# Attention: two heads summed in one strip of 32 PSUM rows, with values padded by zeros, and an output projection over 256 rows instead of 512

## The chip, the cores and the metric

The kernel runs on 1 core of one Trainium2 chip. The metric is the device time of one execution in microseconds; lower is better. The engines named below are TensorE (PE; its weight loads are listed as PEld), VectorE (DVE), ScalarE (ACT), GpSimd (POOL) and SyncE (SP), which here issues most transfers.

## The reference, cut to what matters

Input x has 8 batches of 256 tokens of 256 features. Four layers follow one another, each added to x: attention, a mixture-of-experts layer, a gated delta-rule layer, and the mixture layer again. Only attention is changed. With 16 heads of 16 features each:

```python
q = _split_heads(x @ Wq.T + bq)          # x is layer-normed here
k = _split_heads(x @ Wk.T + bk)
v = _split_heads(x @ Wv.T + bv)
scores = jnp.einsum('bhqd,bhkd->bhqk', q, k) * SM_SCALE
attn = jax.nn.softmax(scores, axis=-1)
out = jnp.einsum('bhqk,bhkd->bhqd', attn, v)
out = out.transpose(0, 2, 1, 3).reshape(B, S, E)
return out @ Wo.T + bo
```

Everything is float32.

## The kernel before, in words

The engines run separate programs, ordered by semaphores that are written out by hand. Attention goes through the 8 batches one after the other; batches 1 to 6 are a loop on every engine. In a batch the 16 heads form four groups G = 0 to 3 of four heads, j = 0 to 3.

In one group, PE multiplies q by k (`scores_pe`, L428) for the four heads into four PSUM banks. DVE takes the row maxima (`top_dve`, L534), ACT the exponentials and their sums (`exp_act`, L623), DVE the reciprocals of the sums (`sums_dve`, L540), and POOL scales the probabilities (`scale_pool`, L682). PE turns the probabilities (`turn_probs_pe`, L445), DVE copies three of the four turned heads out of PSUM and ACT the fourth (`probs_dve` L546, `probs_act` L631), and PE multiplies them by the values (`values_pe`, L461).

`values_pe` runs eight matmuls for a group: 2 blocks of keys times 4 heads. The stationary operand is 128 keys by the 16 columns of one head. Head j of a group writes PSUM rows 32j to 32j+15 of bank 6; groups with even G write the first 256 columns of that bank, groups with odd G the other 256. The upper 16 rows of each strip of 32 stay zero from a memset at the start (L589). After two groups ACT copies the bank, 512 columns, to `oT` (`o_act`, L636).

`out_pe` (L474) projects: for each of 2 blocks of tokens it accumulates over `QB` = 4 blocks of 128 rows, so 512 rows of which half are zero, with the rows of Wo padded by zeros in the same way on the host (`padded`). Each float32 matmul other than a transpose stands as two matmul instructions in the trace, so L474 has 16 of them for one batch. DVE adds the result to x (`attn_x_dve`, L552). Where x of that batch is complete, PE turns the normed x of the next batch (`prep_turn`, L361).

PE works one group ahead of itself. In group G of batch a its program is: scores of G; values of G-2 (or of the batch before); turn heads 0 and 1 of G-1; one insert; turn head 2; one more insert; turn head 3. The inserts are the projections: the second half of q and k at G = 0 (L403); the values' first and second half at G = 1 (`v_pe`, L415); the output projection of the batch before, then `prep_turn`, at G = 2; q and k of the next batch at G = 3. The last batch's output projection runs alone at the end of attention.

DVE's program in group G = 2 is: reciprocal of head 3 of the group before; maxima of heads 0 and 1; a copy; maximum of head 2; a copy; reciprocal; maximum of head 3; `attn_x_dve`; reciprocal; a copy; reciprocal. `v_dve` (L529) adds the bias to the values and writes them to SBUF; it stands twice in group 1, and the second `v_pe` waits for the first `v_dve`, since both halves use the same PSUM bank.

At the start SP issues the loads in this order: the first two tiles of x, nine constants, eight arrays of the attention weights (Wo last, 512 KB), then the other 14 tiles of x and the weights of the later layers. DVE waits for all of x and the attention weights before it clears bank 6.

Of the kernel before, what the change touches and what calls it, by code (L numbers as in the profile page):

```python
# [19 lines left out]
ACT = mybir.ActivationFunctionType  # L20
AX = mybir.AxisListType

P = 128
NBATCH = 8
T = 256
# [5 lines left out]

HEADS, HD = 16, 16
HP = 32
QB = HEADS * HP // P
HB = P // HD
SM_SCALE = 0.5

# [31 lines left out]
def build(nc, io, stages=4):  # L69
    ctx = ExitStack()  # L70
    with ctx:
# [44 lines left out]
        def carve(n, where="arena"):  # L116
            a = used[where]
            used[where] = a + n
            t = arena if where == "arena" else small
            assert used[where] <= (ARENA if where == "arena" else 840), used  # L120
            return t[:, a:a + n]

        def view(ap, pattern, **k):
            return ap.rearrange(pattern, **k)
# [21 lines left out]
        after_attn_weights = used["arena"]  # L146
        qm = view(carve(KD * 2 * T), "p (b a n) -> p b a n", b=KD, a=2)
        kT = view(carve(KD * T), "p (b n) -> p b n", b=KD)
        v = view(carve(TT * D), "p (t n) -> p t n", t=TT)
        probs = view(carve(8 * TT * T), "p (s t n) -> p s t n", s=8, t=TT)  # L150
        probsT = view(carve(8 * TT * T), "p (s t n) -> p s t n", s=8, t=TT)
        oT = view(carve(QB * T), "p (k n) -> p k n", k=QB)
# [67 lines left out]
        def bank(n, pattern=None, **k):  # L220
            return banks[n][:, :] if pattern is None else banks[n][:, :].rearrange(pattern, **k)
# [227 lines left out]
        def values_pe(pe, a, G):  # L449

            Q = GROUPS * a + G
            pe.wait_ge(pt_dve, 3 * Q + 3)
            pe.wait_ge(pt_act, Q + 1)
            if G % 2 == 0:
                at_least(pe, o_sb, 2 * a + G // 2)
                pe.wait_ge(v_sb, 2 * a + G // 2 + 1)
            o = bank(OBANK, "p (g n) -> p g n", g=2)
            for kt in range(TT):
                for j in range(4):
                    h = head_of(G, j)  # L460
                    ins = nc.tensor.matmul(o[HP * j:HP * j + HD, G % 2, :], v[:, kt, h * HD:(h + 1) * HD],  # L461
                                           probsT[:, 4 * (G % 2) + j, kt, :], start=(kt == 0), stop=(kt == TT - 1))
            ins.then_inc(pv_done, 1)

        def out_pe(pe, a, tail):
# [59 lines left out]
        def v_dve(dve, a, half):  # L525
            dve.wait_ge(v_ps, 2 * a + half + 1)
            b = bank(FBANK)[:, 0:TT * P].rearrange("p (t n) -> p t n", t=TT)
            cols = slice(half * P, (half + 1) * P)
            nc.vector.tensor_tensor(v[:, :, cols], b, bv[:, cols].unsqueeze(1).to_broadcast([P, TT, P]), ALU.add)\  # L529
                .then_inc(v_sb, 1)  # L530

        def top_dve(dve, a, G, j):
            dve.wait_ge(s_ps, HEADS * a + 4 * G + j + 1)
# [52 lines left out]
                    prep_apply(dve, a + 1, prep)  # L586

        def attn_all_dve(dve, steps):
            nc.vector.memset(bank(OBANK), 0.0)  # L589
            for half in range(KD):  # L590
                ins = nc.vector.tensor_tensor(bqm[:, half, :], qmask[:, :], bq[:, half:half + 1].to_broadcast([P, 2]), ALU.mult)
            ins.then_inc(bank_clear, 1)
            prep_norm(dve, steps, 0, 0)
            attn_dve(dve, steps, 0, False, True, 1)
            start = steps.n
            with dve.Fori(1, NBATCH - 1) as a:
                steps.turn(start + STEPS_ATTN * (a - 1))
                attn_dve(dve, steps, a, True, True, a + 1)
            assert steps.n == STEPS_ATTN, steps.n
            last = NBATCH - 1  # L600
            steps.turn(start + STEPS_ATTN * (last - 1))
            attn_dve(dve, steps, last, True, False, None)
            sums_dve(dve, last, GROUPS - 1, 3)
            for j in range(3):
                probs_dve(dve, last, GROUPS - 1, j)
            attn_x_dve(dve, last)
# [26 lines left out]

        def o_act(act, a, half):
            act.wait_ge(pv_done, GROUPS * a + 2 * (half + 1))
            nc.scalar.activation(oT[:, 2 * half:2 * half + 2, :], bank(OBANK, "p (g n) -> p g n", g=2), ACT.Copy)\  # L636
                .then_inc(o_sb, 1)

        def attn_act(act, a, prev, nxt, prep):
# [1561 lines left out]
def laid_out(inp):  # L2201

    def g(n):
        return np.asarray(inp[n])

    def by_rows(w):

        return np.ascontiguousarray(w.reshape(KD, P, -1).transpose(1, 0, 2))

    def padded(w):  # L2210

        out = np.zeros((QB, 4, HP, w.shape[1]), w.dtype)
        heads = w.reshape(QB // 2, 4, 2, HD, -1)
        out[:, :, :HD] = heads.transpose(0, 2, 1, 3, 4).reshape(QB, 4, HD, -1)
        return out.reshape(HEADS * HP, -1)

    def spread(v):
        return np.ascontiguousarray(np.broadcast_to(v, (P, v.shape[-1])))

    a = "L0_attn_a_"  # L2220
    b = "L0_attn_b_"
    f = "L0_ffn_"
    r = {"x": np.ascontiguousarray(g(a + "x").reshape(NBATCH * T, D))}
    for n, key in (("wq", "Wq"), ("wk", "Wk"), ("wv", "Wv")):
        r[n] = by_rows(g(a + key).T)
    r["wo"] = np.ascontiguousarray(padded(g(a + "Wo").T).reshape(QB, P, D).transpose(1, 0, 2))
    for n in ("bq", "bk"):
        r[n] = np.ascontiguousarray(g(a + n).reshape(KD, P).T)
    r["bv"], r["bo"] = spread(g(a + "bv")), spread(g(a + "bo"))
    r["wgu"] = by_rows(np.concatenate([g(f + "w_gate"), g(f + "w_up")], 2).transpose(1, 0, 2).reshape(D, E * 2 * HID)).reshape(P, -1)  # L2230
    r["wsg"] = by_rows(np.concatenate([g(f + "shw_gate"), g(f + "shw_up")], 1))
    wd = np.zeros((2, P, E, D), np.float32)
    wd.reshape(2 * P, E, D)[:HID] = g(f + "w_down").transpose(1, 0, 2)
    r["wde"] = np.ascontiguousarray(wd.transpose(1, 0, 2, 3)).reshape(P, -1)
    sd = np.zeros((len(SBLK) * P, D), np.float32)
    sd[:HSH] = g(f + "shw_down")
    r["wsd"] = np.ascontiguousarray(sd.reshape(len(SBLK), P, D).transpose(1, 0, 2))
    r["wr"] = by_rows(np.concatenate([g(f + "gate_w"), g(f + "shgate_w")[None]], 0).T)
    wz = by_rows(g(b + "w_qkvz").T).reshape(P, KD, NK, GROUP, P)
    r["wqkv"] = np.ascontiguousarray(wz[:, :, :, 0:4]).reshape(P, KD, -1)  # L2240
    r["wzz"] = np.ascontiguousarray(wz[:, :, :, 4:6]).reshape(P, KD, -1)
    ba = g(b + "w_ba").reshape(NK, 2, R, D).transpose(1, 0, 2, 3).reshape(2 * NV, D)
    r["wba"] = by_rows(ba.T)
    r["wout"] = np.ascontiguousarray(g(b + "w_out").T.reshape(NV, P, D).transpose(1, 0, 2))
    cw = g(b + "conv_w")
    r["convw"] = np.ascontiguousarray(np.concatenate([
        cw[:NK * P].reshape(NK, 1, P, TAPS), cw[NK * P:2 * NK * P].reshape(NK, 1, P, TAPS),
        cw[2 * NK * P:].reshape(NK, R, P, TAPS)], 1).transpose(2, 0, 1, 3))
    r["dt_bias"], r["A_log"] = spread(g(b + "dt_bias")), spread(g(b + "A_log"))
    r["normw"] = np.ascontiguousarray(g(b + "norm_weight")[:, None])  # L2250
    r.update(consts())
    return r
# [15 lines left out]
```

## Time and profile before

| | us |
|---|---|
| median of 3 runs | 2024.67 |
| range of the 3 runs | 2023.11 to 2031.83 |
| the profiled execution | 2030.42 |
| its span, first to last instruction | 2028.6 |
| PE busy (share of the span) | 1739.5 (86%) |
| DVE busy | 1309.2 (65%) |
| ACT busy | 918.3 (45%) |
| POOL busy | 918.5 (45%) |

A span is the time from the first to the last instruction of the execution. Busy shares are averages over four layers with different limits. Attention takes the stretch from about 20 to 320 us of the span; the rest belongs to the other three layers. A chain of waits is followed back from the last instruction to whatever released each step.

### The profile page before, as it was taken

Reading aid. Unit: us, or ns where it says so; the run is one execution under the profiler, and the core shown is the slowest. Engines: PE = TensorE matmul, PEld = TensorE weight load, DVE = VectorE, ACT = ScalarE, POOL = GpSimd, SP = SyncE. Lnnn points to the kernel's source line nnn. Section 1 sums busy time; section 2 is a strip of 40 time slices with the busy share of each in tenths; the row PEclk is TensorE's granted clock in tenths of the full one; section 3 lists DMA queues with packets and bytes.
Section 4 is the critical chain, followed back from the end, with each engine's and each line's share of the span. In section 5 each row is a group of like instructions: output and inputs, shape, how many; then the busy total and the mean of one; then the engine's idle time right before and its main releaser. Section 6 shows DMA issues by size and latency. Waiting matters only on the chain.

```text
span 2028.6 us, 37420 instructions
## 1 busy us (share of the span) xinstructions
PE 1739.5 (86%) x10964; PEld 1456.6 (72%) x10964; DVE 1309.2 (65%) x3843; ACT 918.3 (45%) x3071; POOL 918.5 (45%) x2063
## 2 busy tenths in 40 slices
PE   3778887999557999999998999999999997789990
PEld 2556566867335888888887888888878886678770
DVE  3676774322586888788887888878878863433222
ACT  2665662133334555546555456555555542211330
POOL 1544551600645654673574465456556544106006
PEclk9998997999777999999999999999999998869995
DMA  9200000223310111111111121111211121302224
GB/s 332 115 0 0 0 1 1 85 87 102 95 23 13 30 43 43 35 32 41 34 40 44 27 50 31 43 35 35 48 25 40 43 44 30 131 1 107 81 94 129
DMA packets 153895, 111.11 MB, mean 55 GB/s; under 512 B 109808, under 2 KB 139632, under 8 KB 152944
## 3 DMA queue, kind: packets, MB, share of 16 engines
q1 hardware_dynamic: 147568, 92.14, 16.0%
q0 software_dynamic: 6144, 16.79, 2.5%
q8 instruction: 84, 1.38, 0.3%
q14 instruction: 99, 0.81, 0.1%
HBM read 79.78 MB, written 34.21 MB: 56 GB/s over the span
## 4 chain that ended last, share of the span: by engine, by line
PE 73%; DVE 12%; issue 5%; POOL 4%; ACT 3%; DMA 2%; SPq 1%; DVEq 0%; POOLq 0%; ACTq 0%
PE bank L1240 9%; PE bank L1697 5%; PE bank L1406 5%; PE bank L922 5%; PE bank L866 4%; PE bank L945 3%; PE bank L1621 3%; PE bank L1578 3%; PE bank L1338 3%; PE bank L1453 3%; PE bank L1475 2%; PE bank L893 2%; POOL arena L1083 2%; PE bank L428 2%; PE bank L445 2%
## 5 line engine op out<-in xcount | busy, mean ns | idle before, releaser
L1264 DVE SCALAR_TENSOR_TENSOR arena<-bank,convw,arena 128x255 f32<-128x255 f32 (+2 forms) x768 | 327.9, 476 | 19.3 <-ACT arena L1254 10.3
L1240 PE MATMUL bank<-xT,big 128*128 128x256 f32 x1024 | 251.0, 391 | 3.1 <-issue 2.0
L1524 POOL TENSOR_TENSOR arena<-arena 128x126 f32<-128x126 f32 (+22 forms) x496 | 178.0, 359 | 128.2 <-DMA arena<-in_eye 92.9
L1240 PEld LDWEIGHTS bank<-xT,big 128*128 128x128 f32 x1024 | 194.5, 197 | 28.8 <-issue 2.4
L1526 POOL TENSOR_TENSOR arena<-arena 128x126 f32<-128x126 f32 (+22 forms) x496 | 184.4, 372 | 38.9
L682 POOL TENSOR_TENSOR arena<-arena,rsums 128x512 f32<-128x512 f32 x128 | 130.0, 1040 | 144.3 <-DVE rsums L540 144.3
L1254 ACT ACTIVATE arena<-bank,convw 128x256 f32<-128x256 f32 x256 | 105.6, 468 | 177.9 <-PE bank L1240 177.7
L1670 POOL TENSOR_TENSOR arena<-arena,small 128x1024 f32<-128x1024 f32 x32 | 60.7, 1898 | 276.6 <-DVE small L1662 275.6
L1083 POOL DMA_INDIRECT arena<-ys_rows,posi x64 | 61.5, 961 | 247.2 <-DMA ys_rows<-arena 228.3
L623 ACT ACTIVATE arena<-bank,negmax 128x256 f32<-128x256 f32 x256 | 118.4, 477 | 74.9 <-DVE negmax L534 71.6
L1406 PE MATMUL bank<-big,xT 128*128 128x256 f32 x512 | 126.1, 389 | 0.0
L1697 PE MATMUL bank<-wout,arena 128*128 128x256 f32 x512 | 124.7, 388 | 0.0
L966 DVE TENSOR_TENSOR arena<-arena,bank 128x176 f32<-128x176 f32 x78 | 26.4, 338 | 146.2 <-ACT arena L960 146.2
L1372 DVE SCALAR_TENSOR_TENSOR arena<-bank,small,arena 128x256 f32<-128x256 f32 x256 | 106.0, 476 | 14.6 <-PE bank L1338 12.0
L534 DVE TENSOR_REDUCE negmax<-bank 128x2 f32<-128x512 f32 x128 | 84.4, 681 | 47.0 <-PE bank L428 47.0
L1077 POOL DMA_INDIRECT xs_rows<-arena,posi x64 | 62.1, 971 | 103.9 <-DVE posi L834 85.0
L1697 PEld LDWEIGHTS bank<-wout,arena 128*128 128x128 f32 x512 | 94.9, 195 | 11.2 <-ACT arena L1684 0.3
L1406 PEld LDWEIGHTS bank<-big,xT 128*128 128x128 f32 x512 | 92.2, 190 | 12.8
L445 PE MATMUL bank<-ident,arena 128*128 128x128 f32 x512 | 78.0, 294 | 20.4 <-DVE arena L546 20.3
L1348 DVE TENSOR_TENSOR_SCAN arena<-bank,ident 128x128 f32<-128x128 f32 x256 | 87.5, 404 | 10.9 <-PE bank L1329 9.1
L1635 DVE TENSOR_TENSOR arena<-bank,arena 128x256 f32<-128x256 f32 x64 | 27.1, 424 | 99.0 <-PE bank L1697 84.3
L445 PEld LDWEIGHTS bank<-ident,arena 128*128 128x128 f32 x512 | 62.4, 151 | 39.8 <-DVE arena L546 16.6
(286 smaller groups left out, 4380.2 us busy)
## 6 DMA issues: line engine op xcount, KB each, us to landing
wout<-in_wout SPq DMA_DIRECT2D x32, 512.0 KB, 4.1
arena<-xs_rows SPq DMA_DIRECT2D x26, 384.0 KB, 3.3
ys_rows<-arena SPq DMA_DIRECT2D x78, 128.0 KB, 1.7
arena<-u_blocks SPq DMA_DIRECT2D x32, 256.0 KB, 3.9
xs_rows<-in_zero SPq DMA_DIRECT2D x1, 4992.0 KB, 35.8
arena<-in_wde SPq DMA_DIRECT2D x2, 2048.0 KB, 16.9
big<-in_wqkv SPq DMA_DIRECT2D x1, 4096.0 KB, 18.5
u_blocks<-arena SPq DMA_DIRECT2D x128, 32.0 KB, 1.6
```

The lines of the kernel that those rows point to most:

```text
L445: ins = nc.tensor.transpose(b[:, kt, t * P:(t + 1) * P], probs[:, 4 * (G % 2) + j, t, kt * P:(kt + 1) * P], ident[:, :])
L623: ins = nc.scalar.activation(probs[:, 4 * (G % 2) + j, t, :], b[:, t, :], ACT.Exp, bias=negmax[:, j, t:t + 1], accum_out=sums[:, j, t:t + 1])
L682: nc.gpsimd.tensor_tensor(probs[:, slot, :, :], probs[:, slot, :, :], rsums[:, slot, :].unsqueeze(2).to_broadcast([P, TT, T]), ALU.mult).t ...
L1083: nc.gpsimd.indirect_dma_start(yg[:, i, c, :], None, ys_dram[:, :], bass.IndirectOffsetOnAxis(posi[:, c, i:i + 1], 0))\
L1240: ins = nc.tensor.matmul(b[:, j, :], wqkv[:, k, w0 + j * P:w0 + (j + 1) * P], xT2[:, par, k, :], start=(k == 0), stop=(k == KD - 1))
L1254: ins = nc.scalar.activation(y[:, j, :], b[:, j, :], ACT.Copy, scale=convw[:, 2 * p + s, 2 * e + j, TAPS - 1:TAPS])
L1264: ins = nc.vector.scalar_tensor_tensor(y[:, j, back:], b[:, j, 0:T - back], convw[:, 2 * p + s, 2 * e + j, TAPS - 1 - back:TAPS - back], y ...
L1372: nc.vector.scalar_tensor_tensor(UP[:, n, 2 * c + h, :, :], b[:, c, :, :], nbs[:, s, c, h:h + 1], DT[:, 2 * c + h, :].unsqueeze(1).to_broa ...
L1406: ins = nc.tensor.matmul(b[:, c, :], src[:, k, c * P:(c + 1) * P], wzz[:, k, 2 * n * P:2 * (n + 1) * P], start=(k == 0), stop=(k == KD - 1))
L1524: psteps.link(nc.gpsimd.tensor_tensor(t, Yb[:, 0:nt, k:k + 1].to_broadcast([P, nt, w]), Ub[:, k, k + 1:].unsqueeze(1).to_broadcast([P, nt, ...
L1526: ins = nc.gpsimd.tensor_tensor(Yb[:, 0:nt, k + 1:], Yb[:, 0:nt, k + 1:], t, ALU.add)
L1697: ins = nc.tensor.matmul(b[:, t, :], xnT[:, s, h, t * P:(t + 1) * P], wout[:, pv % 2, R * s + h, :], start=(pv == 0 and s == 0 and h == 0 ...
```

## The change

Values are stored with 32 columns for each head: an even head has its 16 features in columns 0 to 15 and zeros in 16 to 31, an odd head the other way round. The zeros are written once, by a memset of the whole of `v` at the start, which stands in the place of the memset of bank 6. `values_pe` uses 32 stationary columns and writes all 32 rows of a strip. The groups G and G+1 (G even) write the same 256 columns of the bank: only the first matmul of the even group starts the sum anew, and the odd group's matmuls add to it. As a pair of groups holds heads 2j and 2j+1 in strip j, the 128 rows are then the 128 features of half the heads in their own order, without zeros. So `oT` and Wo have two blocks of 128 rows in place of four (`QB` is 2), ACT copies 256 columns after two groups instead of 512, the output projection accumulates over 2 blocks, and Wo goes to the chip unpadded (256 KB). `v_dve` writes with two additions, one for the even heads and one for the odd, each of 128 elements a partition in runs of 16.

```diff
-QB = HEADS * HP // P
+QB = HEADS * HD // P
@@
-        v = view(carve(TT * D), "p (t n) -> p t n", t=TT)
+        v = view(carve(TT * 2 * D), "p (t h n) -> p t h n", t=TT, h=HEADS)
@@ values_pe
-            o = bank(OBANK, "p (g n) -> p g n", g=2)
+            o = bank(OBANK)[:, 0:T]
             for kt in range(TT):
                 for j in range(4):
                     h = head_of(G, j)
-                    ins = nc.tensor.matmul(o[HP * j:HP * j + HD, G % 2, :], v[:, kt, h * HD:(h + 1) * HD],
-                                           probsT[:, 4 * (G % 2) + j, kt, :], start=(kt == 0), stop=(kt == TT - 1))
+                    ins = nc.tensor.matmul(o[HP * j:HP * j + HP, :], v[:, kt, h, :], probsT[:, 4 * (G % 2) + j, kt, :],
+                                           start=(kt == 0 and G % 2 == 0), stop=(kt == TT - 1 and G % 2 == 1), skip_group_check=True)
@@ v_dve
-            cols = slice(half * P, (half + 1) * P)
-            nc.vector.tensor_tensor(v[:, :, cols], b, bv[:, cols].unsqueeze(1).to_broadcast([P, TT, P]), ALU.add)\
-                .then_inc(v_sb, 1)
+            heads, cols = slice(half * HEADS // 2, (half + 1) * HEADS // 2), slice(half * P, (half + 1) * P)
+            for e in range(2):
+                ins = nc.vector.tensor_tensor(v[:, :, heads, :].rearrange("p t (i e) n -> p t i e n", e=2)[:, :, :, e, e * HD:(e + 1) * HD],
+                                              b.rearrange("p t (i e n) -> p t i e n", e=2, n=HD)[:, :, :, e, :],
+                                              bv[:, cols].rearrange("p (i e n) -> p i e n", e=2, n=HD)[:, :, e, :]
+                                              .unsqueeze(1).to_broadcast([P, TT, HEADS // 4, HD]), ALU.add)
+            ins.then_inc(v_sb, 1)
@@ attn_all_dve
-            nc.vector.memset(bank(OBANK), 0.0)
+            nc.vector.memset(v.rearrange("p t h n -> p (t h n)"), 0.0)
@@ o_act
-            nc.scalar.activation(oT[:, 2 * half:2 * half + 2, :], bank(OBANK, "p (g n) -> p g n", g=2), ACT.Copy)\
+            nc.scalar.activation(oT[:, half, :], bank(OBANK)[:, 0:T], ACT.Copy)\
                 .then_inc(o_sb, 1)
@@ laid_out
-    r["wo"] = np.ascontiguousarray(padded(g(a + "Wo").T).reshape(QB, P, D).transpose(1, 0, 2))
+    r["wo"] = by_rows(g(a + "Wo").T)
```

## Rows read from the trace of the kernel before

**Rows 1.** The page: its first line, with the span of the profiled execution.

```profile
span 2028.6 us, 37420 instructions
```

**Rows 2.** Chain of waits, us 193 to 213: start us, us, engine, tile, line.

```profile
195.77 3.47 PE bank L474 x16
...
199.39 0.70 DVE x L552
...
200.31 0.65 PE bank L361 x4
...
201.40 1.08 PE bank L428 x16
202.47 0.99 PE bank L461 x16
```

**Rows 3.** Instructions in time, DVE: start us, us, line, shapes [idle before <-releaser].

```profile
197.25 0.67 DVE L534 TENSOR_REDUCE negmax<-bank 128x2 f32<-128x512 f32 x1
199.39 0.69 DVE L552 TENSOR_TENSOR x<-bank,x 128x512 f32 x1 [1.47 <-PE bank L474]
```

**Rows 4.** Instructions in time, ACT: the last exponential of group 2.

```profile
198.78 0.20 ACT L623 ACTIVATION_READ_ACCUMULATOR arena<-bank,negmax 128x1 f32 x1
```

**Rows 5.** Waits, us 25 to 325: who waited for whom, total us, times, longest.

```profile
DVE x L552 <- PE bank L474: 15.9, 8, 6.2
...
PE bank L415 <- DVE arena L529: 10.8, 8, 1.5
```

**Rows 6.** Instructions in time, us 301 to 320: group 2 of the last batch, then the tail.

```profile
301.35 0.20 ACT L623 ACTIVATION_READ_ACCUMULATOR arena<-bank,negmax 128x1 f32 x1
301.38 0.69 DVE L552 TENSOR_TENSOR x<-bank,x 128x512 f32<-128x512 f32 x1 [0.89 <-PE bank L474]
...
302.14 1.15 PE L428 MATMUL bank<-arena 32*128 32x256 f32 x16
...
314.72 0.60 ACT L636 ACTIVATE arena<-bank 128x512 f32<-128x512 f32 x1 [1.26 <-PE bank L461]
...
315.37 3.72 PE L474 MATMUL bank<-arena 128*128 128x256 f32 x16 [0.71 <-ACT arena L636]
319.13 0.69 DVE L552 TENSOR_TENSOR x<-bank,x 128x512 f32<-128x512 f32 x1 [6.17 <-PE bank L474]
```

**Rows 7.** Groups by line and shape: count | busy us, mean ns | idle us before.

```profile
L428 PEld LDWEIGHTS bank<-arena 32*128 32x128 f32 x512 | 26.4, 212 | 32.4 <-issue 17.1 <-ACT arena L623 9.4 <-ACT arena L615 4.4
L461 PEld LDWEIGHTS bank<-arena 128*16 128x16 f32 x512 | 12.2, 99 | 21.1 <-issue 10.7 <-DVE arena L546 2.7 <-ACT arena L631 2.0
...
L529 DVE TENSOR_TENSOR arena<-bank,arena 128x256 f32<-128x256 f32 x16 | 6.7, 420 | 10.4 <-PE bank L415 10.4
L822 DVE TENSOR_TENSOR arena<-rtc,bank 128x128 f32<-128x128 f32 x2 | 0.6, 277 | 0.0
L1589 DVE SCALAR_TENSOR_TENSOR arena<-bank,small,arena 128x128 f32<-128x128 f32 x128 | 35.8, 342 | 18.7 <-PE bank L1578 18.7
...
L981 ACT ACTIVATE arena<-bank 128x256 f32<-128x256 f32 x78 | 29.6, 380 | 5.8 <-PE bank L945 5.8
```

**Rows 8.** The start: DVE memsets by group, and the transfers of us 9 to 20.

```profile
L589 DVE MEMSET bank<- 128x512 f32 x1 | 0.5, 485 | 11.7 <-DMA x<-in_x 11.7
L1023 DVE MEMSET arena<- 128x160 f32 x2 | 0.4, 192 | 0.0
...
DMA packets 2626, 3.96 MB, mean 360 GB/s; under 512 B 367, under 2 KB 2415, under 8 KB 2569
```

**Rows 9.** Busy us by stretch: length; PE, PEld, DVE, ACT, POOL; granted clock; DMA.

```profile
162.40:199.39 36.99, 29.94 (x246) 22.27 (x245) 24.78 (x71) 21.77 (x77) 17.64 (x18) 0.86 0.00 0
199.39:234.38 34.99, 27.43 (x247) 20.82 (x245) 25.20 (x72) 21.73 (x77) 17.62 (x18) 0.95 0.00 0
...
187.50:190.00 2.50, 1.41 (x6) 1.41 (x7) 1.76 (x7) 2.02 (x9) 2.30 (x3) 0.50 0.00 0
195.00:197.50 2.50, 2.50 (x17) 2.29 (x15) 2.12 (x5) 2.01 (x9) 0.09 (x1) 1.00 0.00 0
```

More of the change, by code:

```diff
@@ L2208, in by_rows @@
         return np.ascontiguousarray(w.reshape(KD, P, -1).transpose(1, 0, 2))
[L2210 to L2215, printed above, removed]
     def spread(v):
```

## The prediction

> **What bounds the kernel now.** The change touches attention alone, some 300 of 2028.6 us [rows 1], so the question is what sets the pace inside one attention batch. I read the chain of waits first: it tells whether the shortened step lies on the path at all. In batch after batch it passes through the whole output projection: PE's L474 for 3.47 us, then the addition to x on DVE, the turn of the next batch's x on PE, the last turned head, and the scores of group 3 [rows 2]. The reader should see that PE's program order makes this path: the scores of group 3, which feed DVE, ACT and POOL, stand behind the addition's result. The same chain shows this projection seven times inside the loop and once in the tail.
>
> Then the instructions in time, engine by engine around that point, for what would be late next. DVE waits for the projection 1.47 us in a middle batch [rows 3]; over all eight it waits 15.9 us [rows 5], of which 0.89 belong to the last batch's group 2 and 6.17 to the tail [rows 6], so the six others share 8.84 us, 1.47 each. That number, and not the length of the projection, bounds the gain. ACT has finished the exponentials of group 2 at 198.98 [rows 4], while PE starts the scores that need them at 201.40 [rows 2]. Last, busy time by batch: PE is busy 27.4 us of 35.0 or 29.9 us of 37.0 [rows 9], more than any other engine, but not all the time; a batch is a chain through four engines.
>
> **The change, part by part.**
>
> *Output projection in the loop.* It falls from 16 to 8 matmul instructions. 3.47/16 is 217 ns each [rows 2], so it takes 1.74 us and PE is ready 1.73 us sooner. DVE, though, must first finish its maximum of head 3, which starts at 197.25 and lasts 0.67 us [rows 3], to 197.92. The projection would end at 195.77 + 1.74 = 197.51, before that. So the addition moves from 199.39 to about 197.92, by 1.47 us, and 0.26 us of PE's gain is lost waiting for DVE. Everything behind it follows: turn of x, last turned head, scores of group 3 from 201.40 to 199.93, which is still behind ACT's 198.98 by 0.95 us [rows 4]. The engines fed by these scores all wait for them, so I expect no second limit. Six batches (the loop's) give 6 x 1.47 = 8.8 us.
>
> *Group 2 of the last batch.* There is no turn of x there; the scores start at 302.14, and need ACT's exponentials, which end at 301.35 + 0.20 = 301.55 [rows 6]. PE is ready 1.73 us sooner but ACT allows 0.6 us. Gain 0.6 us.
>
> *Tail.* Nothing stands beside it: ACT's copy of the bank, the projection, the addition [rows 6]. The projection loses 8 x 217 ns, 1.73 us. The copy falls from 512 to 256 columns; the nearest row of an ACT copy of 256 PSUM columns is 0.38 us [rows 7] against 0.60 [rows 6], 0.22 us less. Gain 1.95 us. The 15 other copies also shorten, but the chain does not pass through them; I count them as nothing. If DVE's maximum no longer hid the copy in group 3, each would be worth up to 0.22 us.
>
> *Values.* The count of matmuls and their 256 moving columns stay; the weight load grows from 16 to 32 columns. No row has 32 columns. Between the rows of 16 columns (99 ns) and of 128 (212 ns) one column costs 1.0 ns [rows 7], so one load costs 16 ns more. Loads run beside the matmuls of other strips, so only the first of a group shows: 32 groups x 0.016 = 0.5 us. Lower bound nothing; no gain, as nothing in the group gets shorter. Upper bound: the scores, with loads of 128 columns and the same 16 matmul instructions, take 1.08 us where values take 0.99 [rows 2], so 32 x 0.09 = 2.9 us. That the odd group adds to the even one's sum I count as nothing, as the second block of keys already adds in the kernel before.
>
> The Trainium skill, "TensorEngine Tiling (Array Packing)", section Tiling Modes, lists four tiles of 128 rows by 32 columns that work independently. By it the four strips still overlap at 32 columns and the group stays at 0.99 us. No run so far shows such a stationary operand.
>
> *Bias of the values.* One addition of 256 elements (420 ns) becomes two of 128. The nearest row is a PSUM addition of 128 elements, 277 ns [rows 7]; two make 554, 134 ns more without overlap. With DVE starting the next instruction before the last has written, perhaps half of that shows: 0.07 us. The farther row of a three-operand form, 342 ns, gives 264 ns more [rows 7]; the lower bound is nothing. The first of the two stands on the path, since PE waits for it in all eight batches, 10.8 us in total [rows 5]; queued behind it on DVE are a reciprocal and a copy. The second is followed by DVE work for the next batch, which has slack before PE's next scores; I count it as nothing. Cost 8 x 0.07 = 0.5 us, bounds 0 and 2.1. Runs of 16 elements with a stride are not in the trace; I take them at the rate of whole rows.
>
> *Start.* The memset of 512 PSUM columns costs 485 ns; for 1024 in SBUF I extend from the row of 160 columns at 192 ns, 0.83 ns a column: 0.91 us, 0.43 more [rows 8]. It waits for x, so it is on the path. Wo's load is 256 KB smaller and stands ahead of x on SP's queue; at 360 GB/s [rows 8] that is 0.73 us sooner if the transfers are strictly one after the other, nothing if they share. I take 0.4. The two cancel; bounds -0.3 and +0.5.
>
> **The sum.** Gains 8.8 + 0.6 + 1.95 = 11.4; costs 0.5 + 0.5 + 0 = 1.0; net 10.4 us. The profiled execution took 2030.42 us, 1.8 around its span of 2028.6 [rows 1], and would become 2020.0. The median of the runs shown is 2024.67, 5.7 below the profiled one; the edits don't depend on what separates those runs, so I forecast 2024.67 - 10.4 = 2014.3 us. With the unknown costs at their ends (values 0 to 2.9, bias 0 to 2.1, start -0.3 to +0.5) the net is 11.7 to 5.9 us, 2013.0 to 2018.8.
>
> **The rivals.**
>
> *The clock moves.* Each batch has a stretch at a granted clock of 0.50, PE's 1.2 GHz level, after PE idled while values wait for DVE; some have a second one. Of five whole batches between additions three take 37.0 us at a mean clock of 0.86 and two 35.0 at 0.95 [rows 9]. The same program does both, so it depends on timing that the change shifts. If all five go short, 6 us are gained on top: 2008. If both short ones go long, 4 us are lost: 2018.3. Against: PE's order and idle places stay, and either sign can come.
>
> The Trainium skill, "TensorE: Matmul & The Clock Gate", Part 1, says that the default state is throttled and that sustained activity releases it. By that rule, removing dense projection work would favour the worse side of this rival. The trace agrees that the half rate follows idle stretches; it does not show that the projection is what keeps the clock up, since the granted clock is 1.00 in the stretch in which it begins [rows 9].
>
> *The gain is hidden in the loop.* Another chain (POOL's scaling, or ACT's exponentials) takes the place of the projection at group 3, and only the last batch and the tail gain: 2.55 - 1.0 = 1.6 us, 2023.1. For: POOL and ACT are close behind in a chain through all engines. Against: ACT's 0.95 us of slack after the shift, and DVE's reciprocals that feed POOL stand behind the addition and move with it.
>
> *The strips no longer overlap.* If matmuls with 32 columns run one after the other, a group of values takes 16 x 217 ns = 3.47 us in place of 0.99, 32 x 2.48 = 79 us more: 2094. It decides from 10.4/32 = 0.33 us a group, that is from 1.32 us. For: nothing in the trace has 32 columns. Against: the scores fill whole strips of 32 rows and overlap [rows 2].
>
> *The change doesn't do what it says.* If DVE's maximum were not next in line but the projection's halving showed in full, 1.73 us a batch, 1.6 more would be gained: 2012.7. It lies inside the range.
>
> **How the numbers follow.** Forecast (with its last variant) 0.62; clock better 0.10; clock worse 0.14; hidden 0.10; strips serial 0.04. The predicted time is the forecast's, 2014.3. A range for 8 in 10 takes in the forecast with its bounds, the clock's worse end with half of the unknown costs above it, and most of the better end: 2009 to 2021; the hidden and the serial case stay out. About 0.5%, 10.1 us, is what a measurement of this kernel can tell from no change, and the forecast lies almost on that line, at 0.52%. I give the forecast an even split, and the clock's better end goes to faster: faster 0.48, within 0.5% 0.48 (with clock worse and hidden), slower 0.04.
>
> **What would show it.** Right: L474 with 64 instructions in all and 1.74 us a batch; DVE's wait before the addition near zero; additions 1.4 to 1.5 us closer together at equal clock; the group of values at 1.0 us; the tail's addition 1.9 us sooner behind the copy. Wrong: batch stretches of unchanged length, with a new longest wait at group 3; values above 1.1 us; a second addition L529 in PE's waits; more batches at a clock of 0.86.

## The result, and the profile after

The changed kernel takes 2007.9 us (median of 4 runs, 2006.61 to 2009.6) against 2026.83 us for the kernel before (4 runs, 2023.11 to 2031.83): the ratio is 0.9908, with a 95% interval of 0.989 to 0.9927. That is 18.9 us less. The forecast was 10.4 us less, 2014.3, with a range of 2009 to 2021: the direction was right, the time lies just below the range. The later medians of the kernel before, 2028.7 to 2031.2 us in four further sets of runs on four chips, suggest that its first median of 2024.67 lay low; the ratio does not depend on that.

The profiled execution of the changed kernel took 2007.81 us. First lines of its page:

```profile
span 2005.9 us, 37308 instructions
## 1 busy us (share of the span) xinstructions
PE 1715.0 (86%) x10900; PEld 1437.5 (72%) x10900; DVE 1313.0 (65%) x3859; ACT 917.0 (46%) x3071; POOL 916.6 (46%) x2063
```

PE has 64 matmul instructions fewer, as it should: 8 in each of 8 projections.

The chain of waits in a middle batch, us 180 to 195 (start us, us, engine, tile, line), answers [rows 2]. Lines up to 527 kept their numbers; the maximum is now L538, the reciprocal L544, the copy L550, the addition to x L556:

```profile
184.97 1.00 PE bank L461 x16
185.97 0.60 PE bank L445 x4
...
187.21 0.68 DVE negmax L538
187.89 0.60 DVE arena L550
188.49 0.07 DVE rsums L544
188.56 0.29 DVE negmax L538
...
189.06 0.69 DVE x L556
189.75 0.21 issue
189.97 0.65 PE bank L361 x4
```

The projection L474 is gone from the chain of the loop's batches; it stands there only in the last batch and in the tail. Between the values and the addition the path now runs over DVE's own program: maxima and copies, one behind the other. The same on DVE's row of instructions in time, against [rows 3]:

```profile
188.48 0.67 DVE L538 TENSOR_REDUCE negmax<-bank 128x2 f32<-128x512 f32 x1
189.06 0.68 DVE L556 TENSOR_TENSOR x<-bank,x 128x512 f32 x1
```

No idle time stands before the addition, where 1.47 us stood. Of the eight waits in [rows 5] one is left, the tail's (waits of us 25 to 310: who, for whom, total us, times, longest):

```profile
DVE x L556 <- PE bank L474: 4.2, 1, 4.2
```

The prices of the other edits, first as groups by line (count, busy us, mean ns, idle before):

```profile
L461 PEld LDWEIGHTS bank<-arena 128*32 128x32 f32 x512 | 13.7, 111 | 20.3 <-issue 10.2 <-DVE arena L550 2.7 <-ACT arena L635 2.0
L530 DVE TENSOR_TENSOR arena<-bank,arena 128x128 f32<-128x128 f32 x32 | 7.7, 283 | 9.7 <-PE bank L415 9.7
```

Then as instructions in time, for the start and the tail:

```profile
19.36 0.91 DVE L593 MEMSET arena<- 128x1024 f32 x1 [10.96 <-DMA x<-in_x]
...
301.65 0.38 ACT L640 ACTIVATE arena<-bank 128x256 f32<-128x256 f32 x1 [1.27 <-PE bank L461]
...
302.09 1.99 PE L474 MATMUL bank<-arena 128*128 128x256 f32 x8 [0.49 <-ACT arena L640]
304.12 0.69 DVE L556 TENSOR_TENSOR x<-bank,x 128x512 f32<-128x512 f32 x1 [4.24 <-PE bank L474]
```

Each is close to its estimate: 12 ns more for a load of 32 columns (forecast 16), 0.91 us for the memset (0.91), 0.38 us for the copy (0.38), 283 ns for one addition of the bias (277).

Where the profiled executions differ, by marks in the instructions in time. The last two columns are the measured difference and the forecast for that part:

| part | before, us | after, us | measured | forecast |
|---|---|---|---|---|
| start to the first turn of x | 25.61 | 25.37 | -0.2 | 0 |
| to the first addition to x | 64.91 | 61.16 | -3.8 | -1.4 |
| five whole batches | 180.90 | 170.86 | -10.0 | -6.8 |
| to the addition in the last batch | 29.96 | 29.13 | -0.8 | -0.5 |
| tail | 17.75 | 17.60 | -0.2 | -1.9 |
| first mixture layer to the first delta-rule work | 213.6 | 213.2 | -0.4 | 0 |
| first delta-rule batches (L1146 to the first L1635 of the kernel before) | 144.5 | 138.9 | -5.6 | 0 |
| the rest | 1351.4 | 1349.7 | -1.7 | 0 |

Attention gave 15.0 us, two thirds of the 22.7 between these two executions. That of the kernel before lies 3.6 us above its median of 2026.83, so not all of the 22.7 is the change's. The batches show what was missed (busy us by stretch: length; PE, PEld, DVE, ACT, POOL; granted clock; DMA), one batch from addition to addition, the tail, and the first delta-rule batches:

```profile
189.06:223.24 34.18, 26.71 (x237) 19.98 (x236) 25.21 (x74) 21.47 (x77) 17.68 (x19) 0.90 0.00 0
...
286.52:304.12 17.60, 12.32 (x106) 7.60 (x104) 8.73 (x23) 7.22 (x25) 8.10 (x14) 0.90 0.00 1
517.30:656.20 138.90, 91.14 (x453) 74.44 (x454) 108.95 (x309) 63.74 (x192) 75.64 (x189) 0.80 0.16 39
```

The same stretches of the kernel before (its batches stand in [rows 9]):

```profile
301.38:319.13 17.75, 13.25 (x120) 8.86 (x118) 8.74 (x22) 6.79 (x23) 7.49 (x13) 1.00 0.01 2
532.70:677.20 144.50, 94.80 (x454) 77.23 (x455) 109.81 (x310) 63.69 (x192) 77.34 (x193) 0.78 0.16 38
```

The kernel before mixed batches of 37.0 us at a granted clock of 0.86 and of 35.0 us at 0.95. The changed kernel has neither: all five take 34.15 to 34.19 us at 0.90. The tail, at 1.00 before, is at 0.90 after. So the two kernels can't be subtracted batch by batch without the clock beside it.

A mean clock in between is a mix of two levels, 1.00 (2.4 GHz) and 0.50 (1.2 GHz). In the changed kernel a batch has one stretch at half rate, of some 7 us:

```profile
178.10:184.90 6.80, 5.44 (x32) 3.92 (x29) 3.80 (x14) 3.20 (x13) 4.11 (x4) 0.50 0.00 0
```

In the kernel before a batch of 37.0 us has two, of some 3.5 and 7 us, and a batch of 35.0 us one of some 3.5 us (the stretches take in a little of their edges):

```profile
173.40:176.90 3.50, 3.50 (x25) 2.41 (x18) 2.06 (x4) 1.93 (x8) 0.00 (x0) 0.52 0.00 0
187.20:194.20 7.00, 5.61 (x40) 4.12 (x44) 3.85 (x13) 2.91 (x11) 4.07 (x4) 0.52 0.00 0
224.60:228.10 3.50, 3.50 (x20) 3.08 (x24) 1.69 (x6) 1.39 (x5) 2.50 (x4) 0.52 0.00 0
```

### The profile page after: what moved, and what is told of

Same layout as the page of the kernel before. It is cut to its first block, busy times and chain, and to the rows that moved or that the text cites. A ratio compares the mean times of both kernels' runs of the same rounds, so it can differ in the third digit from the quotient of the medians.

```text
span 2005.9 us, 37308 instructions
## 1 busy us (share of the span) xinstructions
PE 1715.0 (86%) x10900; PEld 1437.5 (72%) x10900; DVE 1313.0 (65%) x3859; ACT 917.0 (46%) x3071; POOL 916.6 (46%) x2063
## 4 chain that ended last, share of the span: by engine, by line
PE 71%; DVE 13%; issue 5%; POOL 5%; ACT 3%; DMA 1%; SPq 1%; DVEq 0%; POOLq 0%; ACTq 0%
PE bank L1244 9%; PE bank L1701 5%; PE bank L1410 5%; PE bank L926 5%; PE bank L870 4%; PE bank L949 3%; PE bank L1582 3%; PE bank L1625 3%; PE bank L1457 3%; PE bank L1342 3%; PE bank L897 2%; PE bank L1479 2%; DVE negmax L538 2%; PE bank L428 2%; POOL arena L1087 2%
## 5 line engine op out<-in xcount | busy, mean ns | idle before, releaser
L538 DVE TENSOR_REDUCE negmax<-bank 128x2 f32<-128x512 f32 x128 | 84.3, 680 | 46.4 <-PE bank L428 46.4
```

Source lines behind the costliest of these rows:

```text
L538: nc.vector.tensor_reduce(negmax[:, j, :], bank(SBANK[j], "p (t n) -> p t n", t=TT), AX.X, ALU.max, negate=True).then_inc(mx_done, 1)
```

## The experiments

Two theories. **A:** the projection is the whole of the structural gain, and what came on top of the forecast is granted clock. **B:** some 8 us lie in another part of the change. Every kernel below was timed against the kernel before on its own chip.

### The kernel before, once more

> The kernel before, unchanged. Both theories: ratio 1.00 within 0.3%. Theory A (the time that was gained beyond the forecast is granted clock: where the half-rate stretches fall): its batches, addition to addition, again mix lengths of about 35 and 37 us, and the stretch from the end of attention to the end of the first delta-rule batches differs by some us from the first profile. Theory B (the time beyond the forecast is a structural part of the change): the batch lengths and that stretch repeat those of the first profile of the kernel before, 36.2 us on average.

Measured: 2027.9 us, ratio 0.9993 [0.9975, 1.001]. Its five batches take 37.0, 34.9, 37.0, 37.0 and 35.0 us; two of them, and the delta-rule stretch:

```profile
127.34:162.26 34.92, 27.41 (x246) 20.84 (x245) 25.14 (x71) 21.76 (x77) 17.68 (x18) 0.95 0.00 0
162.26:199.27 37.01, 30.05 (x247) 22.26 (x245) 25.11 (x72) 21.76 (x77) 17.65 (x18) 0.86 0.00 0
532.90:674.10 141.20, 92.79 (x454) 75.71 (x455) 109.95 (x310) 63.75 (x192) 75.26 (x187) 0.78 0.16 39
```

The two lengths come back, in another order, and the delta-rule stretch is 3.3 us shorter than in the first profile with not one instruction changed. As theory A expects.

### The projection issued twice in the changed kernel

```diff
-                for k in range(QB):
+                for k in [*range(QB), *range(QB)]:
```

> The changed kernel with every matmul of the output projection issued twice (the sum is started anew, so the value is the same), 16 instructions a batch as before the change; all else of the change stays. Theory A: the projection is the whole of the gain, so this kernel is back at the level of the kernel before, ratio 0.998 to 1.002 (2023 to 2031 us), batches of 35 or 37 us, and DVE waits 1.3 to 1.5 us for the projection in each of the six loop batches. Theory B: some 8 us of the gain lie elsewhere in the change (copies, values, shorter program) and stay: ratio 0.995 to 0.997, about 2018 us.

Measured: 2031.05 us, ratio 1.001 [0.9999, 1.0022]. All of the gain is gone. Two batches:

```profile
163.09:198.12 35.03, 27.47 (x246) 21.06 (x245) 25.26 (x73) 21.46 (x77) 17.71 (x18) 0.95 0.00 0
198.12:235.20 37.08, 30.03 (x247) 22.49 (x245) 25.31 (x74) 21.47 (x77) 17.69 (x18) 0.86 0.00 0
```

And DVE's wait before the addition, from the waits of us 25 to 325:

```profile
DVE x L556 <- PE bank L474: 15.6, 8, 6.0
```

With 16 instructions the mix of 35 and 37 us is back, with the wait of [rows 5]. At equal clock a batch is some 0.1 us longer than before the change: that is the price of the wider values and the split bias.

### Half of the projection, and nothing else, in the kernel before

```diff
-                for k in range(QB):
+                for k in range(QB // 2):
-                                           start=(k == 0), stop=(k == QB - 1))
+                                           start=(k == 0), stop=(k == QB // 2 - 1))
```

> The kernel before with the output projection over two of its four blocks of rows; the other two are left out, so half of the rows are not summed. Nothing else of the change is in it. Theory A: the whole gain is there: ratio 0.990 to 0.992, 2007 to 2011 us, batches of 34.1 us, DVE no longer waits for the projection in the loop. Theory B: only the forecast part, ratio 0.994 to 0.996, 2015 to 2019 us.

Measured: 2011.86 us, ratio 0.9911 [0.989, 0.9933], and batches of 33.90 to 34.08 us, all at 0.90:

```profile
155.32:189.37 34.05, 26.69 (x237) 19.80 (x236) 25.05 (x72) 21.73 (x77) 17.66 (x19) 0.90 0.00 0
```

Of DVE's eight waits for the projection the tail's is left:

```profile
DVE x L552 <- PE bank L474: 4.5, 1, 4.5
```

The median lies just above the 2011 expected, the ratio where the change's own lies. Undone alone, the projection takes the whole gain away; done alone, it brings the whole gain. Theory B falls: nothing else in the change carries 8 us.

### PE kept busy ahead of the half-rate stretch

In `v_pe`, for the first half only; the values written are the same each time:

```diff
-            for t in range(TT):
+            for t in ([0, 1] * 3 if half == 0 else range(TT)):
```

> The changed kernel with the first half of the value projection issued three times in each batch, so that PE works in the 2.5 us in which it otherwise waits for DVE ahead of the half-rate stretch. Theory A (the half rate follows that idle time and lies on the path): the stretch at 0.50 shrinks or goes, batches fall from 34.2 to 33.0 to 33.6 us, 4 to 8 us less than the changed kernel, ratio 0.987 to 0.989 to the kernel before. Rival (the half rate there costs nothing, or PE's extra work delays the next step): batches of 34.2 us or more, ratio 0.991 or higher.

Measured: 2005.91 us, ratio 0.9881 [0.9863, 0.9898]. Four of five batches take 33.66 to 33.69 us at 0.95, one 35.15 at 0.90:

```profile
117.84:151.50 33.66, 27.68 (x253) 21.28 (x252) 25.22 (x75) 21.44 (x77) 17.68 (x19) 0.95 0.00 0
185.16:220.31 35.15, 29.20 (x253) 22.27 (x252) 25.18 (x74) 21.45 (x77) 17.68 (x19) 0.90 0.00 0
```

16 more matmul instructions a batch make most batches 0.5 us shorter, and their one stretch at half rate is some 3.5 us long instead of 7: the half rate follows PE's idle time, and it costs time on the path. One batch went the other way, and the gain is smaller than expected (33.0 to 33.6). It is the fastest kernel here, but its interval overlaps that of the change.

> The kernel before, with the first half of the value projection issued three times a batch (as in the changed kernel's run with that edit) and nothing of the change. Theory A (in the kernel before, the batches of 37 us are the ones with two half-rate stretches, and clock makes up some 1.2 us a batch of its mean 36.2): the 37 us batches go, batches of about 35 us, ratio 0.993 to 0.997. Rival (the long batches have another cause, or the added work costs as much): batches still mix or all grow, ratio 0.998 or higher.

The same edit on the kernel before: 2023.47 us, ratio 0.9967 [0.9952, 0.9982]. The ratio is as expected, the batches are not: 36.8, 36.8, 35.0, 36.8 and 34.7 us at 0.91, 0.91, 0.95, 0.91 and 0.95. The long batches stayed, at a higher clock: the late stretch at half rate is down to some 3.5 us, but the early one, behind 2.01 us in which PE waits for ACT, is still there. So the idle time that was filled is not the only one ahead of which the clock falls. The five batches are only 0.8 us shorter together (180.1 us against 180.9), so it is luck that the ratio lies where it was expected; where the rest of the gain comes from is open.

### A short wait in each batch of the changed kernel

```diff
                 if G == 2 and prev:
+                    nc.vector.memset(idle, 0.0)      # 128 x 512
                     attn_x_dve(dve, a - 1)
```

> The changed kernel with one more DVE memset of 512 columns (some 0.43 us, from the memset of 1024 at 0.91) right ahead of the addition to x in every batch but the tail, so a batch becomes about 0.43 us longer and nothing else changes. If the place of the half-rate stretches depends on the batch length: batches no longer all have a clock of 0.90, some 35 or more and some 34 us, total off by more than 3 us from the plain sum. If the clock does not depend on it: all batches 34.6 us at 0.90, total 3.0 us above the changed kernel, 2011.

Measured: 2008.89 us, ratio 0.9908 [0.9892, 0.9925], the change's own, though seven waits of 0.40 us (from the memset's start to the addition's) were put on the path. The interval could not tell their 2.8 us from nothing, but the profile can: the five batches take 170.98 us together, against 170.86 without the waits. Two batches and the tail:

```profile
154.50:188.81 34.31, 26.52 (x236) 20.11 (x236) 25.64 (x75) 21.44 (x79) 17.66 (x19) 0.90 0.00 0
188.81:222.83 34.02, 25.76 (x236) 19.44 (x236) 25.65 (x75) 21.45 (x79) 17.67 (x19) 0.95 0.00 0
...
286.73:302.47 15.74, 10.81 (x104) 6.96 (x104) 8.68 (x22) 6.79 (x25) 7.57 (x14) 1.00 0.00 1
```

Batches now alternate between 0.90 and 0.95, so a wait of this size does change the clock, but by less than the first branch said: 34.0 and 34.3 us, and a total 2 us below the plain sum, which is within the noise. This run gives the comparison that the two main profiles can't: the batch at 0.95 without its 0.40 us is 33.6 us, against 34.9 and 35.0 at 0.95 before, 1.3 to 1.4 us less. The forecast had 1.35.

The tail's 15.74 us can't be set against the 17.75 before in the same way, since the wait moves the addition at which it begins. From the scores of group 3 to the last addition no edit stands between the marks. That stretch in this run, in the kernel before (its scores are in [rows 6]) and in the changed kernel:

```profile
287.38:302.47 15.09, 10.81 (x104) 6.96 (x104) 8.03 (x20) 6.14 (x21) 7.49 (x13) 1.00 0.00 1
302.14:319.13 16.99, 12.49 (x113) 8.27 (x112) 7.98 (x20) 6.62 (x21) 7.49 (x13) 1.00 0.01 2
287.71:304.12 16.41, 12.13 (x104) 7.60 (x104) 7.54 (x20) 6.15 (x21) 7.12 (x13) 0.90 0.00 1
```

At 1.00 the tail is 1.9 us shorter, as forecast; the kernel with PE kept busy, which has no such wait, shows 15.08 us. In the profile of the change the clock takes 1.3 us of it back.

### A longer wait in each batch

The same memset with 2300 columns.

> The changed kernel with a DVE memset of 2300 columns, 1.9 us, ahead of the addition to x in every batch but the tail: batches about as long as before the change (35.5 to 36.5 us), projection short. If the way attention's batches ran decides the later stretch: 141 us or more. If the projection decides: 138.9 to 140.4 us. Total 2007.9 + 7 x 1.9 = 2021 us, with 3 us either way for the clock.

Measured: 2049.0 us, ratio 1.0083 [1.0052, 1.0114], far above the expected 2021. PE waits 3.15 us for the addition where it waited 0.80, 2.35 us more. The batches grew from 34.2 us to 40.6 to 40.8 us, four of five, and 37.9:

```profile
132.05:172.82 40.77, 31.15 (x236) 22.57 (x236) 26.73 (x75) 21.48 (x77) 17.66 (x18) 0.79 0.00 0
172.82:210.74 37.92, 28.19 (x236) 21.23 (x236) 27.15 (x75) 21.44 (x77) 17.67 (x18) 0.86 0.00 0
...
556.50:695.80 139.30, 90.33 (x454) 74.15 (x455) 108.94 (x310) 63.68 (x192) 75.65 (x189) 0.81 0.17 39
```

PE's instructions in time behind one of these waits:

```profile
132.90 1.11 PE L362 MATMUL bank<-ident,xn 128*128 128x128 f32 x4 [3.15 <-DVE x L557]
133.80 1.06 PE L446 MATMUL bank<-ident,arena 128*128 128x128 f32 x4
134.79 2.09 PE L429 MATMUL bank<-arena 32*128 32x256 f32 x16
```

The same 16 instructions of the scores that take 1.15 us at full rate take 2.09 behind this wait. Of 6.6 us more in a batch, 2.35 are the wait; PE's busy time grew by about the rest, from 26.7 to 31.2 us for the same instructions (x236, x237), as the clock fell from 0.90 to 0.79. A wait on this path costs up to nearly three times its length.

### One block of the projection in the changed kernel

```diff
-                for k in range(QB):
+                for k in range(QB // 2):
```

with the same bound in `stop`; half of the rows are left out of the sum.

> The changed kernel with the output projection over one of its two blocks; the other is left out, so half of the rows are not summed. Step of the prediction (in the loop DVE's own program sets the addition, so PE's further 0.87 us are worth nothing): batches stay at 34.2 us, only the tail gains 0.87 us, total 2007, ratio to the changed kernel 0.999 to 1.000. Rival (the projection's length still shows): batches of 33.3 us, 6 us less, total 2002.

Measured: 2008.78 us, ratio 0.9904 [0.9887, 0.992], the change's own. The batches stay at 34.13 to 34.18 us; the tail loses 0.86:

```profile
159.57:193.71 34.14, 25.85 (x232) 19.22 (x232) 25.19 (x74) 21.45 (x77) 17.70 (x19) 0.90 0.00 0
291.11:307.85 16.74, 11.47 (x102) 6.85 (x100) 8.74 (x22) 7.22 (x25) 8.11 (x14) 0.90 0.01 2
```

PE's further saving is worth nothing in the loop. DVE's program sets the addition now, as the prediction said.

### Where the later layers' gain comes from

Five kernels move the start of the first delta-rule batches without touching them. In the texts below theory C is that this stretch falls by chance of timing, theory B that it is longer in every kernel with the long projection; the first text's theory A is that its start decides. Chains of DVE memsets of 1024 columns, each waiting for the one ahead, stand between attention and the mixture layer (15, 13 and 30 of them in the changed kernel, 15 and 1 in the kernel before).

```diff
             attn_all_dve(dve, steps)
+            for n in range(15):
+                nc.vector.memset(idle, 0.0).then_inc(idle_sem, 1)
+                dve.wait_ge(idle_sem, n + 1)
             dve.wait_ge(x_done, NBATCH)
```

> The changed kernel with some 14 us of DVE memsets between the end of attention and the mixture layer, so that all later layers start when they do in the kernel before. Theory A (what the later layers gained, 5.6 us up to the end of the first delta-rule batches, hangs on when they start, as the clock falls otherwise): that stretch is back at 141 to 145 us, total 2007.9 + 14 + 2 to 5 = 2024 to 2028 us. Rival (it is a lasting effect of the change): the stretch stays at 139 us, total 2022 us.

> The changed kernel with 13 DVE memsets after attention, 15.5 us, so the mixture layer starts within 1 us of when it does in the kernel before. Theory C: the stretch in the first delta-rule batches falls in 139 to 145 us, and a value above 140 us speaks for it. Theory B: 138.9 to 139.2 us again, total 2007.9 + 15.5 = 2023 to 2025 us.

> The changed kernel with 30 DVE memsets after attention, some 36 us, so the delta-rule layer starts at about 553 us, as in the kernel before with its 18 us wait, where the stretch took 144.0 us. If the late start decides: 141 us or more. If the projection or the way attention ran decides: 138.9 to 140.4 us. Total 2007.9 + 36 = 2044 us, or up to 5 us more.

> The kernel before with some 18 us of DVE memsets between the end of attention and the mixture layer. The stretch from the first to the last mark in the first delta-rule batches took 144.5 and 141.2 us in two profiles of the kernel before, and 138.9 us in the changed kernel even when it started as late as in the kernel before. Theory C (it falls by chance of timing): 139 to 145 us, and not the same as without the wait; total 2028 + 18 + (-5 to +1) = 2041 to 2047 us. Theory B (it is longer in every kernel with the long projection): 141 us or more, total 2045 to 2047 us.

> The kernel before with one DVE memset of 1024 columns after attention, 1.2 us. Theory C: the first delta-rule batches' stretch may fall anywhere in 139 to 145 us, so 139 to 141 us in this profile or the last one speaks for it. Theory B: 141 us or more. Total in either case 2026 to 2031 us.

| kernel | median us, ratio | stretch starts at | stretch, us |
|---|---|---|---|
| changed, 15 memsets | 2027.82, 0.9998 [0.9983, 1.0012] | 534.1 | 138.9 |
| changed, 13 | 2029.93, 0.9994 [0.998, 1.0009] | 531.6 | 140.4 |
| changed, 30 | 2046.75, 1.0086 [1.0053, 1.0119] | 551.6 | 143.6 |
| before, 15 | 2048.82, 1.0075 [1.0048, 1.0102] | 553.0 | 144.0 |
| before, 1 | 2030.59, 0.9998 [0.9979, 1.0017] | 537.9 | 144.1 |

One such memset costs 1.19 us with its wait, so the first of these kernels was put back by some 18 us, not the 14 of its expectation. The medians with 13 and 30 memsets lie 6.5 and 3 us above the plain sums; their profiled executions, 2025.83 and 2045.39 us, 2.5 and 1.8. On the chip that ran the 13 the kernel before took 2031.24 us, 4.4 more than in the first set. The stretch of the changed kernel with 30 memsets:

```profile
551.60:695.20 143.60, 95.49 (x454) 77.64 (x455) 109.06 (x310) 63.73 (x192) 77.70 (x192) 0.76 0.16 38
```

PE has the same instructions as in the 138.9 us of the change, and is busy 95.5 us instead of 91.1 at a clock of 0.76 instead of 0.80. So the short projection alone does not set the stretch: the changed kernel shows 143.6 as well. Nor does a late start alone: the change with the longer wait in each batch started it at 556.5 and took 139.3. All six profiles with a start below 522 took 138.9 to 139.2; above it, ten profiles spread over 138.9 to 144.6. One text at a time the answers contradict each other: 138.9 with 15 memsets is what a lasting effect would give, 140.4 with 13 and 143.6 with 30 are not, and 144.0 and 144.1 in the kernel before fit theory B again (the total of 2048.82 us lies above both of its branches).

Still, the two projections nearly part the sixteen profiles: the six with 16 instructions a batch took 141.2 to 144.6 us, nine of the ten with fewer 138.9 to 140.4. The same shows in all that follows attention: from the tail's addition to the end, less the memsets' waits, the six took 1704.0 to 1709.7 us and the ten 1701.4 to 1706.8, 4 us less on average, and putting the start back did not undo it. So a lasting effect of the shorter projection on the later layers is not ruled out, and what decides where the stretch falls was not found.

These profiles also show attention again. From the first turn of x to the tail's addition it took 293.5 us in the first profile of the kernel before, and 296.1, 297.0 and 299.4 in three more with the same attention (the kernel before once more, and with 15 memsets and 1 behind it). With the change it took 278.8, and 278.5, 279.8 and 278.5 with 15, 13 and 30 memsets behind it. So the two main profiles show the least that attention gained.

Attention itself is moved by 1.7 us in the last kernel:

```diff
+            nc.vector.memset(idle[:, 0:1024], 0.0)
+            nc.vector.memset(idle[:, 1024:2048], 0.0)
             nc.vector.memset(v.rearrange("p t h n -> p (t h n)"), 0.0)
```

> The changed kernel with two more DVE memsets of 1024 columns at the start (0.83 us each to the next, 1.7 us together), so all of attention starts 1.7 us later and no batch changes. If the place of the half-rate stretches in a batch hangs on when attention starts: batches other than 34.2 us at 0.90, total off from 2009.6 by more than 3 us. If it is set by the batch itself: five batches of 34.2 us at 0.90 again, total 2008 to 2012 us.

Measured: 2015.09 us (2008.95 to 2017.13), ratio 0.9927 [0.9903, 0.9952], and again five batches of 34.13 to 34.16 us, all at 0.90. So the start of attention, moved by that much, does not change the pattern. The median lies above the expected 2008 to 2012 (the kernel before took 2031.24 us on this chip) and the profiled execution, 2008.95, within it; the interval covers the change's ratio.

## Why the prediction was right or wrong

**What bounds the kernel: right.** The projection was on the path in every batch. Undone alone and done alone, it moves the whole gain.

**The gain a batch: right in place and size.** 1.47 us for the addition, less some 0.12 for the values and the bias, is 1.35; at equal clock the runs show 1.3 to 1.4. DVE's maximum is next in line, as forecast, and a still shorter projection brings nothing in the loop.

**The tail: right, and hidden in the main profile.** 1.9 us at equal clock, counted from the scores of group 3, against 1.95. In the profile after, a stretch at half rate takes 1.3 us of it back.

**Last batch, values, bias, start: right within 0.3 us each.** In the last batch ACT sets the scores of group 3, as forecast: PE waits 0.99 us for it, and the scores come 0.4 us sooner where 0.5 was forecast. The start's 0.2 us says nothing: the first turn of x comes at 24.5 to 25.6 us in the profiles of either kernel.

**The clock: the step that failed.** The prediction said that the edits don't depend on what separates the runs of the kernel before, put the clock at zero in the sum, and gave it a rival of five batches and two outcomes, all short or all long. A third came: every batch at 34.17 us and 0.90. Against a batch at 0.95 that costs 0.55 us (34.17 against 33.6); the kernel before paid 1.2 (36.18 on average against 34.94). So the batches gave 0.7 us each on top of 1.3, and the five together 3.3 more than forecast. The part up to the first addition gave 2.4 more than forecast, at a mean clock of 0.92 in both kernels, and its cause is open; the tail gave 1.7 less, and the start and the last batch 0.5 more together: 4.5 us net in attention.

The other 7.7 us between the two profiles lie in the later layers, 5.6 of them in the first delta-rule batches, at a clock of 0.80 instead of 0.78 with the same instructions. The prediction put these layers at zero, in the sum and in the range, without a reason. By these two profiles attention's 15.0 us alone would have given a median of 2011.8 us, inside the range; the later layers took it out at the lower end, and why they gained stays open. The runs of the kernel before alone lie between 2020.81 and 2036.23 us.

The rival *clock moves* was the one that came, with the sign that had a chance of 0.10. That its 2008 us was met is luck: the batches gave 3.3 of its 6 us, and the rest came from elsewhere. PE's idle places stayed, as it said: 2.5 and 1.4 us stand ahead of the half-rate stretch after the change, 2.6 and 1.5 before it. The clock that goes with them did not stay. The Trainium skill's rule, "TensorE: Matmul & The Clock Gate", Part 1, that activity releases the throttle, was read as favouring the worse side since dense work is removed. The runs agree with the rule where idle time is concerned (filled, the clock of most batches rises to 0.95; lengthened by 2.35 us, it falls to 0.79), but not with that reading: with less dense work attention's mean clock stayed at 0.92.

**Three readings of the prediction are off, without weight for the result.** An even split of the forecast's 0.62 gives faster 0.41 and within 0.5% 0.55, not 0.48 and 0.48. The forecast's 10.4 us are 0.51% of 2024.67, not 0.52. Of the seven projections on the chain ahead of the tail six are in the loop, and the seventh is in the last batch.

**The other rivals fell.** *Hidden in the loop*: batches are 2 us shorter. *Strips no longer overlap*: the group of values takes 1.00 us [rows 2 have 0.99], as the rule of the Trainium skill's "TensorEngine Tiling (Array Packing)", section Tiling Modes, would have it; a run now shows it.

## What to carry to other kernels

Where a step leaves the path, read the gain from the idle time of the next engine in line, not from the step's length: 1.47 of 1.73 us here, and nothing from the next 0.87. Where PE runs at two rates within one loop body, compare stretches of equal granted clock between marks that the edit does not move, and put the mix into the range with both signs, for every later stage as well. To learn which part of a change carries its gain, undo that part alone and do it alone: two runs settled what the two profiles could not. Where a gain lies in stages that the change does not touch, as some 4 to 8 us do here, say so and leave it open.

## What the runs showed of the hardware that was not expected

A wait on the path can cost much more or much less than its length, through the granted clock: 0.40 us in each batch left five batches 0.12 us longer together, 2.35 us cost 6.6 in four of five batches. PE idle times of the same length (2.5 to 2.6 us, then 1.4 to 1.5) came ahead of half-rate stretches of 3.5 us in some batches and of 7 us in others. A loop's batches can settle on one clock (0.90 in every batch of the change, at two different starts) or mix two (0.86 and 0.95 before, 0.90 and 0.95 in turn with the short wait). Unchanged code hundreds of microseconds later took 138.9 to 144.6 us in sixteen profiles at clocks of 0.76 to 0.81. Weights of 32 columns for each of four strips cost a group of values 1.00 us where 16 columns cost 0.99.
